# A two-layer edge convolution on one core: the order of the prologue's fills, relus, source copies and target loads

**Profile.** One profiled execution on the slowest core, in us unless ns is written; L12 is line 12 of the kernel. 1 busy time (PEld: TensorE's weight loads), 2 busy tenths in 40 slices (PEclk: granted clock), 3 DMA queues, 4 the chain that ended last, 5 costly groups with the idle time before them and its releaser, 6 DMA issues.

```text
span 2159.9 us, 31683 instructions
## 1 busy us (share of the span) xinstructions
PE 1594.8 (74%) x7595; PEld 1335.0 (62%) x7595; DVE 1603.0 (74%) x2041; ACT 1429.3 (66%) x1702; POOL 1589.4 (74%) x1628
## 2 busy tenths in 40 slices
PE   5777777777787878888857776766766676776675
PEld 4666666666676766666646665655655555665565
DVE  5777787777777877787757777777777776777676
ACT  2667676767667767676736666766666666666666
POOL 3777777777777777777737777777777777777775
PEclk8888888878778778787768878888888888788887
DMA  7776666666666676666546666666666666666663
GB/s 224 195 172 163 172 162 172 166 164 162 170 162 171 161 173 160 172 159 173 152 116 156 163 155 166 161 159 160 159 162 158 157 161 154 166 158 161 154 166 100
DMA packets 155563, 350.92 MB, mean 162 GB/s; under 512 B 54032, under 2 KB 86160, under 8 KB 155408
## 3 DMA queue, kind: packets, MB, share of 16 engines
q0 software_dynamic: 77376, 211.39, 38.0%
q1 hardware_dynamic: 77744, 138.95, 26.9%
q10 hardware_dynamic: 416, 0.27, 0.0%
HBM read 332.77 MB, written 17.69 MB: 162 GB/s over the span
## 4 chain that ended last, share of the span: by engine, by line
POOL 29%; issue 20%; PE 19%; DMA 13%; DVE 9%; ACT 7%; SPq 2%; DVEq 1%; POOLq 0%; ACTq 0%
POOL gathered L574 29%; PE ps L1200 12%; DMA gathered<-source_table,src_i 8%; DVE work L867 5%; DMA src_i<-src_cols 4%; ACT ps L658 3%; PE ps L1221 3%; DVE message L887 3%; ACT ps L648 2%; PE ps L1248 1%; ACT ps L660 1%; PE ps L1251 1%; PE ps L1164 1%; DMA target_table<-work 0%; SPq L394 0%
## 5 line engine op out<-in xcount | busy, mean ns | idle before, releaser
L574 POOL DMA_INDIRECT gathered<-source_table,src_i x1612 | 1579.8, 980 | 551.6 <-issue 504.4
L1200 PE MATMUL ps<-right,left 128*128 128x256 f32 x3224 | 1056.4, 485 | 444.6 <-DVE message L887 423.0
L1200 PEld LDWEIGHTS ps<-right,left 128*128 128x128 f32 x3224 | 739.6, 240 | 621.9 <-DVE message L887 271.1
L658 ACT ACTIVATE ps<-work 128x1024 f32<-128x1024 f32 x404 | 414.4, 1026 | 676.0 <-DVE work L867 676.0
L867 DVE TENSOR_TENSOR work<-ps,gathered 128x1024 f32<-128x1024 f32 x404 | 490.3, 1214 | 150.3 <-DMA gathered<-source_table,src_i 103.3
L1221 PEld LDWEIGHTS ps<-onehot,message 128*128 128x128 f32 x3224 | 495.6, 222 | 35.0 <-DVE message L887 4.8
L876 DVE SCALAR_TENSOR_TENSOR work<-work,ps 128x1024 f32<-128x1024 f32 x404 | 488.4, 1209 | 29.1 <-issue 28.7
L1221 PE MATMUL ps<-onehot,message 128*128 128x64 f32 x3224 | 473.9, 297 | 4.2 <-DVE message L887 4.2
L660 ACT ACTIVATE ps<-ps 128x1024 f32<-128x1024 f32 x404 | 406.4, 1006 | 12.9
L664 ACT ACTIVATE ps<-ps 128x1024 f32<-128x1024 f32 x404 | 400.3, 991 | 0.1
L887 DVE TENSOR_TENSOR message<-ps,work 128x512 f32<-128x512 f32 x404 | 276.1, 684 | 136.5 <-ACT ps L648 136.2
(11 more groups left out here) (78 smaller groups left out, 271.8 us busy)
## 6 DMA issues: line engine op xcount, KB each, us to landing
dst_b<-dst_row SPq DMA_DIRECT2D x136, 384.0 KB
left<-edge_feats SPq DMA_DIRECT2D x136, 384.0 KB, 4.6
gathered<-source_table,src_i POOLq DMA_INDIRECT x1612
right<-target_table SPq DMA_DIRECT2D x136, 64.0 KB, 4.9
source_table<-pair_tables SPq DMA_DIRECT2D x33, 128.0 KB
target_table<-pair_tables SPq DMA_DIRECT2D x33, 128.0 KB
source_table<-gathered SPq DMA_DIRECT2D x5, 640.0 KB, 3.4
target_table<-work SPq DMA_DIRECT2D x5, 640.0 KB, 8.2
```

The source lines that it names most:

```text
L574: pool.indirect_dma_start(out=gathered[:, slot, k * C:(k + 1) * C], out_offset=None, in_=source_table[layer][0:nodes, :], in_offset=bass.I ...
L658: nc.scalar.activation(half, z[:, h, 0:width], ACT.Abs).then_inc(act_step, 1)
L1200: last = nc.tensor.matmul(ps[:, Z_AT[h] + k * C:Z_AT[h] + (k + 1) * C], left[:, q, e:e + P], right[:, layer, q, :], start=True, stop=True)
```

**Old kernel.**

| what | us |
|---|---|
| time, median of 3 runs | 2161.98 (2160.51 to 2165.83) |
| the profiled execution, own time | 2161.7 |
| its span in the trace | 2159.9 |
| first gather starts | 41.49 |
| GpSimd's one long wait later, on the store of the last table part before layer 2 | 28.4 |

**Task.**

```python
h = jnp.maximum(_layernorm(x, axis=-1), 0.0)
for layer in (1, 2):                       # _cgconv
    z = jnp.concatenate([h[dst], h[src], edge_attr], axis=-1)
    msg = sigmoid(z @ Wf + bf) * softplus(z @ Ws + bs)
    out = segment_sum(msg, dst) / maximum(cnt, 1.0)[:, None]
    h = (out - rmean) * rsqrt(rvar + 1e-5) * gamma + beta + h
return x + h
```

**Patch.** GpSimd clears `counts` ahead of building the identity matrix, and lists node numbers only on the path for unsorted targets. ScalarE takes the relu of a unit right after the next unit's deviation, for two units, and interleaves the other relus with the source copies; it loads the next function table after the copies. The plan no longer swaps two of its items. The host lays out each group's first target (`firsts`, and in window order `pair_firsts`); two small loads bring them, and TensorE's spreading of them over the partitions goes, as do three VectorE operations that built `windows`.

```diff
-        if UNITS > 2:
-            PLAN[-2], PLAN[-3] = PLAN[-3], PLAN[-2]
...
+            sp.dma_start(first_i[:, :], firsts.rearrange("(a g) -> a g", a=1).broadcast_to([P, GROUPS]))\
+                .then_inc(firsts_landed, 16)
+            sp.dma_start(windows[:, :], pair_firsts.rearrange("(a g) -> a g", a=1)).then_inc(windows_ready, 16)
...
             nc.gpsimd.memset(ident[:, :], 0.0).then_inc(filled, 1)
+            nc.gpsimd.memset(counts[:, :], 0.0).then_inc(constants_ready, 1)
             pool.wait_ge(filled, 4)
...
-            nc.gpsimd.iota(node_ids[:, :], [[1, NODES]], base=0, channel_multiplier=0,
-                           allow_small_or_imprecise_dtypes=True).then_inc(constants_ready, 1)
-            nc.gpsimd.memset(counts[:, :], 0.0).then_inc(constants_ready, 1)
             nc.gpsimd.memset(sums[:, :], 0.0).then_inc(g_added, 1)
...
             with pool.Else():
+                nc.gpsimd.iota(node_ids[:, :], [[1, NODES]], base=0, channel_multiplier=0,
+                               allow_small_or_imprecise_dtypes=True).then_inc(nodes_listed, 1)
...
-            AHEAD = min(3, UNITS)
+            AHEAD = 2
             for u in range(UNITS):
                 take_deviation(u)
-                if u >= AHEAD:
-                    take_rows(u - AHEAD)
-            nc.scalar.preload_act_table_set("natural_log_exp_and_others")
+                if 0 < u <= AHEAD:
+                    take_rows(u - 1)
             for kind, l, u in PLAN:
-                if l == 0 and kind == "t" and u >= UNITS - AHEAD:
+                if l == 0 and kind == "t" and u >= AHEAD:
                     take_rows(u)
                 elif l == 0 and kind == "s":
                     take_source(0, u)
+            nc.scalar.preload_act_table_set("natural_log_exp_and_others")
...
-            nc.vector.tensor_copy(base_row[0:1, 1:GROUPS + 1], dst_i[0:1, 0:TILES:GROUP]).then_inc(base_row_ready, 1)
+            dve.wait_ge(firsts_landed, 16)
+            nc.vector.tensor_copy(base_row[0:1, 1:GROUPS + 1], first_i[0:1, :]).then_inc(base_row_ready, 1)
+            nc.vector.tensor_copy(base[:, :], first_i[:, :]).then_inc(base_step, 1)
...
-            dve.wait_ge(base_spread, 1)
-            nc.vector.tensor_copy(base[:, :], ps[:, TABLE_AT:TABLE_AT + GROUPS]).then_inc(base_step, 1)
...
-            nc.vector.memset(fours[:, 0:1, 0:2], 0).then_inc(windows_ready, 1)
-            nc.vector.tensor_copy(fours[:, :, 2:4], firsts).then_inc(windows_ready, 1)
-            nc.vector.tensor_copy(fours[:, 1:PAIRS, 0:2], firsts[:, 0:PAIRS - 1, :]).then_inc(windows_ready, 1)
...
             def sum_in_window():
                 pe.wait_ge(in_window_ready, 1)
+                wait_taken(pe, ("t", 0, UNITS - 1))
...
-            pe.wait_ge(constants_ready, 3)
+            pe.wait_ge(constants_ready, 4)
...
-                        if layer == 0 and kind == "s" and u == max(UNITS - 3, 0):
-                            spread_base()
```

More of the change, by code:

```diff
@@ L49, in padded_nodes, with cgconv_kernel @@
     return -(-(nodes + WINDOW + 1) // (P * UNIT)) * P * UNIT
-def cgconv_kernel(nc, nodes, edges, x_rows, x_cols, src_cols, dst_cols, dst_row, edge_feats, w_src, w_dst,
+def cgconv_kernel(nc, nodes, edges, x_rows, x_cols, src_cols, dst_cols, dst_row, firsts, pair_firsts,
+                  edge_feats, w_src, w_dst,
                   w_edge, bias, params, out):
@@ L127, in cgconv_kernel @@
         dst_rel = sb("dst_rel", [P, TILES])
+        first_i = sb("first_i", [P, GROUPS], I32)
         base_row = sb("base_row", [1, GROUPS + 2])
@@ L177, in cgconv_kernel @@
         constants_ready = sem("constants_ready")
+        nodes_listed = sem("nodes_listed")
+        firsts_landed = sem("firsts_landed")
         stats_ready = sem("stats_ready")
@@ L188, in cgconv_kernel @@
         base_row_ready = sem("base_row_ready")
-        base_spread = sem("base_spread")
         in_window_ready = sem("in_window_ready")
@@ L762, in _ @@
             nc.vector.tensor_scalar(edge_gate, edge_gate, -1.0, None, ALU.mult).then_inc(weights_ready, 1)
-            dve.wait_ge(base_spread, 1)
-            nc.vector.tensor_copy(base[:, :], ps[:, TABLE_AT:TABLE_AT + GROUPS]).then_inc(base_step, 1)
             dve.wait_ge(base_step, 2)
-            dve.wait_ge(constants_ready, 7)
+            dve.wait_ge(constants_ready, 6)
             nc.vector.tensor_scalar(window_ids[:, :], base[:, :], part_id[:, 0:1], None, ALU.add)\
@@ L772, in _ @@
                                     ALU.subtract).then_inc(base_step, 1)
-            firsts = dst_i[0:1, 0:TILES:GROUP].rearrange("a (i k) -> a i k", k=2)
-            fours = windows[0:1, :].rearrange("a (i k) -> a i k", k=4)
-            nc.vector.memset(fours[:, 0:1, 0:2], 0).then_inc(windows_ready, 1)
-            nc.vector.tensor_copy(fours[:, :, 2:4], firsts).then_inc(windows_ready, 1)
-            nc.vector.tensor_copy(fours[:, 1:PAIRS, 0:2], firsts[:, 0:PAIRS - 1, :]).then_inc(windows_ready, 1)
             nc.vector.memset(hT[:, NODES:COLS], 0.0).then_inc(padded, 1)
@@ L787, in _ @@
             dve.wait_ge(filled, 4)
+            dve.wait_ge(base_row_ready, 1)
             nc.vector.tensor_tensor(gaps[:, :], base_row[0:1, 1:GROUPS + 2], base_row[0:1, 0:GROUPS + 1],
@@ L985, in windows_of @@
                 def windows_of(i):
-                    dve.wait_ge(windows_ready, 3)
+                    dve.wait_ge(windows_ready, 16)
                     _, found = nc.values_load_multi_w_load_instructions(
@@ L1066, in general_messages @@
             def general_messages(layer):
-                dve.wait_ge(constants_ready, 7)
+                dve.wait_ge(nodes_listed, 1)
                 with dve.Fori(0, TILES) as t:
@@ L1368, in laid_out @@
         "dst_row": d,
+        "firsts": np.ascontiguousarray(d[::GROUP * P]),
+        "pair_firsts": np.ascontiguousarray(np.concatenate(
+            [np.pad(d[::GROUP * P].reshape(-1, 2)[:-1], ((1, 0), (0, 0))), d[::GROUP * P].reshape(-1, 2)],
+            axis=1).reshape(-1)),
         "edge_feats": e,
```

**After the run.** Change in run time: -0.35%.

The changed kernel took 2153.94 us (median of 15 runs, 2149.94 to 2159.15), the kernel before 2161.98 us (15 runs, 2156.04 to 2168.53). The ratio is 0.9965, with a 95% interval of 0.9955 to 0.9976: 7.6 us less, 5.2 to 9.7. The profiled execution took 2151.2 us itself, its span is 2149.3 us. Its first gather starts at 34.84 us instead of 41.49, 6.65 us earlier.

What follows compares the result with a forecast made beforehand. The prediction took GpSimd's gathers to pace the main loop, so an earlier first gather would shorten the whole. Three prologue savings of about 2.2, 2.2 and 1.4 us sum to 5.8: 2161.98 - 5.8, about 2156.2 us, range 2152.5 to 2160.0.

Steps and rivals of the forecast that it cites:

- The first norm, freed of GpSimd's clearing of the sums: Prologue, VectorE: GpSimd's fills end about 2.8 us earlier, so the norm's 3.70 us nears 1.37; about 2.2 us saved.
- The first relu moved ahead of the later deviations: Prologue, ScalarE to TensorE: the second transpose follows the second norm instead of waiting for the relu; about 2.2 us saved.
- The interleaved relus and the missing matmul that spread the first targets: Prologue, TensorE: a transpose's 1.61 us wait for a relu shrinks and the spread matmul goes; about 1.4 us saved.
- these stores move along: Prologue: the stores of the source units move up with the 5.8 us gained on the path to the flag.
- the 504.4 us that the prediction put between them: Main loop, GpSimd: time between one gather and the next, which with 1,579.8 us busy fills nearly the whole span.
- what counts is how much earlier the first gather starts: Main loop: nothing in it changes, so the first gather's earlier start, 5.8 us, should reach the end nearly whole.
- The feared slower end: Prologue, TensorE: a low clock for four later source units and the first target unit costs 8.2 us, giving about 2164.4.

Runs made afterwards that it cites:

- both together: Kernel before with GpSimd's and ScalarE's edits but without the host's layout, TensorE still spreading the first targets behind the fourth source unit: 2156.73 us, ratio 0.9975.

**Why the prediction came close, and which step was off.**

The prediction was 2156.2 us, 5.8 us under the kernel before, within 2152.5 to 2160.0; measured were 2153.94, with a ratio of 0.9965 (0.9955 to 0.9976). It gave 0.54 to a change within 0.3% and 0.41 to a gain beyond that; the gain of 0.35% came out beyond it, with an interval (0.24 to 0.45%) that holds the line between the two.

**The main cause** is an earlier start of the work in the loop: the first gather starts at 34.84 us instead of 41.49, the first product at 48.47 instead of 55.33, and the 25th gather, the first one whose indices are loaded inside the loop, at 67.11 instead of 74.07. Little or nothing is gained after that: with the flag held back in the changed kernel so that the 25th gather started at 74.14 us, the gain was gone (ratio 1.0006, 0.9997 to 1.0015). One trace of each kernel hinted at a loop shorter by 3.1 us from the first gather to the first of layer 2; across the eight traces that stretch ran from 1061.9 to 1070.1 us with the same loop, so such a hint is scatter.

The prediction added three terms ahead of the flag that opens the loop:

- The first norm, freed of GpSimd's clearing of the sums: 2.2 us predicted, 2.33 measured (3.70 to 1.37 us). The loss was in two overlapping VectorE operations of 2,876 and 2,681 ns instead of about 340, the first of which started 0.01 us after the fill. The Trainium skill says in "SBUF — State Buffer", "Who interferes with whom", that a VectorE instruction in a two-port mode, which a `tensor_scalar` can enter, contends with GpSimd: whoever issues first gets the shared port pair for the whole instruction, and "the other **fully blocks**". The trace agrees, as far as it shows: the two that started during the fill end at 10.42 and 10.48 us, where the fill ends at 10.34, and the next three are at full speed. The trace does not record the mode.
- The first relu moved ahead of the later deviations (four stood before it in the kernel before, at 5.41, 7.47, 12.80 and 15.60 us, not the three of its description): 2.2 us predicted, 2.15 measured (the second transpose moved from 16.54 to 12.06 us, 4.48 with the norm's 2.33).
- The interleaved relus and the missing matmul that spread the first targets: 1.4 us predicted, 2.28 measured. This is the step that was mis-sized. From the second transpose to TensorE's sum of the window check, which gives the flag, the kernel before took 19.66 us (16.54 to 36.20), the changed one 17.38 (12.06 to 29.44). The chain of waits has it as 1.38 us of waiting ahead of the last transpose, 0.36 of the spreading matmul, 0.22 of that transpose itself (0.77 to 0.55) and about 0.3 spread over the units; the prediction took the wait and little of the rest.

Together 6.75 us at the flag (36.42 to 29.67) where 5.8 were predicted. The first gather also waits for the last source unit's store, and by the traces that store, and not the flag, probably held it last in both kernels (no run tested that alone). It comes off the same chain on TensorE and was issued 6.7 us earlier (35.4 to 28.7 us), so the three terms held for the first gather as well; the prediction had said that these stores move along.

The loop's pace was read as a chain of gathers, which keep their time in the changed kernel (1,577.9 us busy for 1,579.8); of the 504.4 us that the prediction put between them, 31.15 are the wait ahead of the first. But "what counts is how much earlier the first gather starts" was too narrow. Two things start the loop: the gathers, and the target tables with the first products, behind which the indices of the 25th gather are loaded. With only the gathers held back by 5.6 us, 1.7 us of gain were left (-0.4 to 4.1); with only the target tables held back, 3.5 (1.3 to 5.6), though the first gather stayed 5.7 us earlier than in the kernel before. The change moved both paths by nearly the same (the first gather by 6.65 us, the first product by 6.86), so the sum came out. That the second path moved as far was luck: the prediction did not ask about it.

The feared slower end, a TensorE clock that stays low for five units, did not come: the first source unit took 3.71 us and the next ones 2.16 in the changed kernel too, where 3.81 and 2.17 stood in the kernel before. In both, TensorE worked without a pause from the second transpose through the second source unit.

Whether the parts add up one by one is not resolved. GpSimd's part alone gained 0.6 us (-1.3 to 2.6) and ScalarE's alone 1.5 (-0.4 to 3.7), both together 5.4 (3.5 to 7.4): the middles add to 2.1, but the intervals are too wide to set that against 5.4. That GpSimd's part alone gave less than its 25th gather moved (3.13 us) is not explained by any run.

**What to carry to other kernels.**

Where the loop runs at one pace from start to end, sum up the prologue as a list of terms on the path to the loop's gate, and add what surrounds a wait that goes (the matmul behind it, small ones beside it), not the wait alone. Then look for the second path that opens the loop: a gain on one of two starts can be taken back by the other. A fill that started 0.01 us ahead of another engine's operation cost that operation nearly the fill's whole length here (2,876 ns instead of 340, beside a fill of 2.81 us); moved so that it ended 0.16 us before that operation, it left it at its usual time.

**What the runs showed of the hardware.**

- A fill of 2.81 us by GpSimd held two norm operations to 2,876 and 2,681 ns, but fills of the same size did not touch VectorE's statistics: the 25 of them took 269 to 295 ns in the kernel before and 273 to 294 in the changed one, with such a fill beside the second five in both. With two GpSimd fills of 2.8 us each put before the first gather, VectorE's taking of the target units from PSUM beside them was not touched either (1.49 us each, as without them).
- The granted clock in the record and the matmuls' own times disagree in the changed kernel. The windows view (stretch, length, busy time, granted clock, DMA share, GB/s) has 0.50 (the lower level, 1.2 GHz) for the kernel before from 8 to 21 us:

```profile
12.00:15.00 3.00, 0.69 (x4) 0.50 1.06 404
15.00:21.00 6.00, 4.46 (x13) 0.50 0.24 101
```

and 1.00 (2.4 GHz) up to 30 us for the changed kernel:

```profile
12.00:15.00 3.00, 2.94 (x10) 1.00 1.07 381
15.00:16.50 1.50, 1.50 (x6) 1.00 1.01 418
```

Yet the first source unit took 3.92 us there by the timeline and the second 2.33, as in the kernel before (4.01 and 2.32). The other six runs are alike: where the record has 1.00 during the first source unit, it took 4.11 and 4.15 us, and where it has 0.50, 3.96 to 4.47, with 2.32 for the second unit in all. So the durations are the better witness here. The Trainium skill warns of it in "TensorE: Matmul & The Clock Gate", "Seeing it yourself": the clock gate's trace events have been seen to be unreliable. The trace agrees.
- Gathers follow one another at 1.25 us (0.95 busy, 0.30 between), but 30 to 49 of the 805 steps of layer 1 took over 1.6 us from start to start, mostly at other places from trace to trace, and none at the same place in all eight; what these steps took over 1.25 us adds up to 18 to 27 us. That scatter is of the size of the effects looked for here, so one trace of each kernel does not resolve them.
